# Cross-attention on one core: block fills spread over the slots, the bias moved from TensorE to GpSimd

## The diff under test

- Of the fills for a batch, three go out in each slot of the batch before it, at the end of SyncE's turn. Only the first batch is filled ahead of the loop, its high parts by ScalarE's queue and its low parts by SyncE's.
- The loads of `w_o`, of the first rows of x and of the three vectors go out inside the first slots.
- The bias is no longer a matmul into the output's PSUM bank. It is loaded to all 128 partitions, and GpSimd adds it to `x_raw` for each of the 64 tiles.
- The rows of the maxima lie at 0 to 7 and 64 to 71, the rest of `max_rows` and `select` is zero, and the two subtracting matmuls read 64 rows each.
- `c_raw` has a place for each of four groups and two chunks, and `c_lo` lies over it.
- At the start the low parts of `wv` are made by GpSimd, those of the first chunk of x by VectorE, and GpSimd sets the ones in `vbd_hi`; the second value product is done ahead of the loop.

```diff
--- before.py
+++ after.py
...
@@ -92,9 +93,12 @@
             wk_raw, _, ctx_raw = tiled(("wk_raw", "wk_hi_place", "ctx_raw"), fp32, raw)
         with ExitStack() as first:
             wk_lo, wk_hi, ctx_lo, ctx_hi, wv_hi = tiled(("wk_lo", "wk_hi", "ctx_lo", "ctx_hi", "wv_hi"), fp32r, first)
-        c_hi, c_lo = [None, None], [None, None]
+
+        c_hi, c_lo, c_raw = [None, None], [None, None], [None, None]
         for odd in range(2):
             c_hi[odd] = sb(f"c_hi{odd}", [P, G, CHUNK], fp32r)
+            with ExitStack() as raw:
+                c_raw[odd] = sb(f"c_raw{odd}", [P, G, CHUNK], fp32, raw)
             c_lo[odd] = sb(f"c_lo{odd}", [P, G, CHUNK], fp32r)
         z = sb("z", [P, 2, DM], fp32)
         y = sb("y", [P, 2, DM], fp32)
...
@@ -152,6 +155,21 @@
             first, col = 64 * half + 32 * head, (P + 64) * pair + DK * head
             return t[first:first + 32, s, :, col:col + DK].bitcast(fp32)
 
+        def fill_keys(queue, b, part, j):
+            t, bd = ((keys_hi, kbd_hi), (keys_lo, kbd_lo))[part]
+            queue.dma_start(key_blocks(bd, b % 2, j),
+                            t[DK * j:DK * (j + 1), b, :, :].bitcast(fp32).rearrange("p g (k i) -> p (g k) i", k=2)
+                            ).then_inc(kbd_filled[b % 2], 16)
+
+        def fill_values(queue, b, part, n):
+            half, head, pair = n // 4, n // 2 % 2, n % 2
+            t, bd = ((values_hi, vbd_hi), (values_lo, vbd_lo))[part]
+            first = KEYS * (b % 2) + 32 * half
+            queue.dma_start(value_blocks(bd, b % 2, half, head, pair),
+                            t[first:first + 32, b // 2, :].bitcast(fp32).rearrange(
+                                "p (g q d) -> p g q d", q=4, d=DK)[:, :, 2 * pair + head, :]
+                            ).then_inc(vbd_filled[b % 2], 16)
+
         block = ctx.enter_context(nc.Block())
 
...
                 sp.wait_ge(x_lo_done, u - KT + 1)
                 load_xT(u)
+
             sp.wait_ge(keys_zeroed, 2)
             sp.wait_ge(keys_lo_done, G)
-            fill_keys(0)
-            sp.wait_ge(bias_lo_done, 1)
-            sp.dma_start(max_rows[65:66, :].bitcast(fp32), inverse[65:66, :]).then_inc(bias_filled, 16)
-            sp.wait_ge(values_zeroed, 3)
+            for j in range(4):
+                fill_keys(sp, 0, 1, j)
+            sp.wait_ge(values_zeroed, 10)
...
-            for u in range(SPLIT_AHEAD, SPLIT_AHEAD + 3):
-                sp.wait_ge(x_lo_done, u - KT + 1)
-                load_xT(u)
+            for n in range(8):
+                fill_values(sp, 0, 1, n)
+
+            def late_loads(t):
+
+                if t == 0:
+                    for u in range(SPLIT_AHEAD, SPLIT_AHEAD + 3):
+                        sp.wait_ge(x_lo_done, u - KT + 1)
+                        load_xT(u)
+                if t < KT:
+                    load(wo_raw, t, woT_v, wo_loaded)
+                if t == 4:
+                    for row, src in ((bias_row, b_o), (gamma_row, gamma), (beta_row, beta)):
+                        sp.dma_start(row[:, :], src.partition_broadcast(P)).then_inc(gains_loaded, 16)
+                if t == 3:
+                    for s in range(2):
+                        sp.dma_start(x_raw[:, s, :], x[s * P:(s + 1) * P, :]).then_inc(x_loaded[s], 16)
+
+            def next_blocks(t):
+
+                b, r = t // PER_BATCH + 1, t % PER_BATCH
+                if b >= BATCHES:
+                    return
+                if r == 0:
+                    wait(sp, scores_done, t)
+                for f in range(3 * r, 3 * r + 3):
+                    if f == 8:
+                        wait(sp, c_product, PER_BATCH * (b - 1))
+                        sp.wait_ge(values_lo_done, b // 2 + 1)
+                    if f < 8:
+                        fill_keys(sp, b, f // 4, f % 4)
+                    else:
+                        fill_values(sp, b, (f - 8) // 8, (f - 8) % 8)
 
             for t in range(SLOTS + OUT_LAG + 2):
                 if t < SLOTS:
 
-                    wait(sp, max_turned_done, t + 1)
+                    sp.wait_ge(max_turned_done, t + 1)
                     wait(sp, shifted_done, t)
                     for pair in range(2):
-                        sp.dma_start(max_rows[32 * pair:32 * pair + 8, :].bitcast(fp32).rearrange(
+                        sp.dma_start(max_rows[64 * pair:64 * pair + 8, :].bitcast(fp32).rearrange(
                             "p (b j) -> p b j", j=32), max_turned[:, :]).then_inc(max_rows_filled, 16)
-                b = t // PER_BATCH + 1
-                if t % PER_BATCH == 0 and 2 <= b < BATCHES:
-                    sp.wait_ge(scores_done, t)
-                    fill_keys(b)
-                if t % PER_BATCH == 1 and 2 <= b < BATCHES:
-                    sp.wait_ge(c_product, t - 1)
-                    fill_values(b)
+                late_loads(t)
...
                     load_xT(u)
+                next_blocks(t)
...
@@ -327,29 +340,23 @@
                     pe.wait_ge(select_filled, 16 * 8)
                 pe.wait_ge(max_rows_filled, 32 * (n + 1))
                 for pair in range(2):
-                    rows = slice(32 * pair, 32 * pair + 8)
+                    rows = slice(64 * pair, 64 * (pair + 1))
                     mm = nc.tensor.matmul(ps_s[:, 2 * (n % 2) + pair, :], select[rows, :], max_rows[rows, :],
                                           start=False, stop=True, skip_group_check=True)
                 mm.then_inc(shifted_done, 1)
-
-            def start_output(i):
-                if i == 0:
-                    pe.wait_ge(bias_filled, 16)
-                    pe.wait_ge(consts_done, 2)
-                    pe.wait_ge(values_lo_done, 4)
-                wait(pe, z_done, i)
-                nc.tensor.matmul(ps_o[:, 0, :], select[64:66, :], max_rows[64:66, :], start=True, stop=False)
 
             def project_output(i):
                 c, t = divmod(i, G)
                 if i == 0:
                     pe.wait_ge(wo_lo_done, KT)
+                    pe.wait_ge(values_lo_done, 4)
+                wait(pe, z_done, i)
                 if t == 0:
                     pe.wait_ge(c_lo_done, G * (c + 1))
                 rows = slice(t * P, (t + 1) * P)
                 three_passes(ps_o[:, 0, :], [((c_hi[c % 2][:, k, rows], c_lo[c % 2][:, k, rows]),
                                               (wo_hi[:, k, :], wo_lo[:, k, :])) for k in range(KT)],
-                             first=False).then_inc(o_product, 1)
+                             ).then_inc(o_product, 1)
 
             def combine_values(n):
                 b, g = n // PER_BATCH, n % G
...
                 to_hi(keys_hi[:, :, g, :], ps_s[:, g, :].rearrange("p (b k) -> p b k", k=KEYS)).then_inc(keys_hi_done, 1)
+            act.wait_ge(keys_zeroed, 2)
+            act.wait_ge(keys_hi_done, G)
+            for j in range(2):
+                fill_keys(act, 0, 0, j)
             queries_to_hi(0)
-            act.wait_ge(bias_loaded, 16)
-            to_hi(max_rows[64:96, :], inverse[64:96, :]).then_inc(bias_hi_done, 1)
+            for j in range(2, 4):
+                fill_keys(act, 0, 0, j)
+            values_to_hi(0)
+            act.wait_ge(values_zeroed, 10)
+            act.wait_ge(values_hi_done, 1)
+            for n in range(4):
+                fill_values(act, 0, 0, n)
+            values_to_hi(1)
+            for n in range(4, 8):
+                fill_values(act, 0, 0, n)
             for u in range(KT, SPLIT_AHEAD):
                 split_x(u)
-            values_to_hi(0)
 
             for t in range(SLOTS + OUT_LAG + 2):
                 n = t - 2
                 if 0 <= n < SLOTS:
                     act.wait_ge(c_product, n + 1)
-                    if n == 0:
-                        act.wait_ge(bias_filled, 16)
                     wait(act, c_raw_done, n)
...
@@ -519,24 +532,15 @@
             for k in range(KT):
                 split_lo(wq_raw, wq_hi, wq_lo, k, wq_hi_done, wq_lo_done)
             for k in range(KT):
-                split_lo(wv_raw, wv_hi, wv_lo, k, wv_hi_done, wv_lo_done)
-            dve.wait_ge(values_zeroed, 2)
-            for half in range(2):
-                for head in range(2):
-                    first = 64 * half + 32 * head
-                    for s in range(2):
-                        last = nc.vector.memset(vbd_hi[first:first + 32, s, :, :].bitcast(fp32).rearrange(
-                            "p g (y c) -> p g y c", c=64)[:, :, 1:3, DK * head:DK * (head + 1)], 1.0)
-            last.then_inc(values_zeroed, 1)
-            dve.wait_ge(consts_done, 1)
-            nc.vector.memset(select[64:96, :].bitcast(fp32), 1.0).then_inc(consts_done, 1)
+                dve.wait_ge(x_hi_done, k + 1)
+                to_lo(x_lo[:, 0, k, :], xT_raw[:, k, :], x_hi[:, 0, k, :]).then_inc(x_lo_done, 1)
             for g in range(G):
                 dve.wait_ge(keys_hi_done, g + 1)
```

(84 more changed lines are left out.)

## The program it belongs to

```python
def reference(x, ctx, w_q, w_k, w_v, w_o, b_o, ln_gamma, ln_beta):
    # x (8, 1024, 512), ctx (8, 64, 512), all fp32; query = x, key = value = ctx
    Q = (x @ w_q.T).reshape(8, 1024, 16, 32).transpose(0, 2, 1, 3)
    K = (ctx @ w_k.T).reshape(8, 64, 16, 32).transpose(0, 2, 1, 3)
    V = (ctx @ w_v.T).reshape(8, 64, 16, 32).transpose(0, 2, 1, 3)
    scores = einsum('bhqd,bhkd->bhqk', Q, K) / sqrt(32)
    c = einsum('bhqk,bhkd->bhqd', softmax(scores), V)
    out = c.transpose(0, 2, 1, 3).reshape(8, 1024, 512) @ w_o.T + b_o
    z = out + x
    mu, var = mean(z, -1), mean((z - mu) ** 2, -1)
    return (z - mu) * rsqrt(var + 1e-5) * ln_gamma + ln_beta
```

## The kernel as it stood

| | us |
|---|---|
| median of 3 runs | 682.78 (680.63 to 684.13) |
| profiled execution, its own time | 681.96 |
| span of the profile | 680.2 |
| PE busy (88% of the span) | 598.6 |
| GpSimd (POOL) busy (70%) | 477.5 |
| VectorE (DVE) busy (70%) | 476.4 |
| ScalarE (ACT) busy (65%) | 443.5 |

### Its profile

One profiled execution on the slowest core, in us unless ns is written; L12 is line 12 of the kernel. 1 busy time (PEld: TensorE's weight loads), 2 busy tenths in 40 slices (PEclk: granted clock), 3 DMA queues, 4 the chain that ended last, 5 costly groups with the idle time before them and its releaser, 6 DMA issues.

```text
span 680.2 us, 8709 instructions
## 1 busy us (share of the span) xinstructions
PE 598.6 (88%) x2602; PEld 434.2 (64%) x2602; DVE 476.4 (70%) x872; ACT 443.5 (65%) x794; POOL 477.5 (70%) x326
## 2 busy tenths in 40 slices
PE   8461878979999799969999799969998999999875
PEld 7351656757777577747777577757775677777543
DVE  6622567857888588857887688857885788888545
ACT  7302687757777477757776677757775777777630
POOL 4200676858888588858887788858885888877660
PEclk9885999998999799989999799979999899999788
DMA  8512111232323423342223433233324332222322
GB/s 311 174 32 77 36 36 35 63 105 92 97 96 77 141 72 96 101 110 85 92 74 73 145 96 98 70 106 97 98 63 110 102 97 82 66 67 67 97 85 85
DMA packets 84223, 63.05 MB, mean 93 GB/s; under 512 B 56752, under 2 KB 56752, under 8 KB 84176
## 3 DMA queue, kind: packets, MB, share of 16 engines
q1 hardware_dynamic: 84176, 62.49, 30.8%
HBM read 39.39 MB, written 16.78 MB: 83 GB/s over the span
## 4 chain that ended last, share of the span: by engine, by line
PE 61%; SPq 22%; issue 4%; ACT 4%; DMA 4%; DVE 4%; POOL 1%; DVEq 0%
PE ps_q L267 21%; PE ps_o L267 20%; SPq L181 12%; PE ps_c L267 10%; PE ps_s L321 6%; SPq L170 4%; PE ps_s L331 4%; DMA max_rows<-max_turned 3%; SPq L234 2%; ACT probs L450 2%; SPq L163 1%; ACT inverse L457 1%; DMA wv_raw<-in_wvT 1%; SPq L249 1%; SPq L160 1%
## 5 line engine op out<-in xcount | busy, mean ns | idle before, releaser
L649 POOL TENSOR_TENSOR p_lo<-probs,p_hi 128x1024 fp32r<-128x1024 f32 x64 | 153.7, 2401 | 51.8 <-ACT p_hi L396 51.8
L657 POOL TENSOR_TENSOR y<-y,gamma_row 128x512 f32<-128x512 f32 x60 | 77.5, 1292 | 68.1 <-ACT y L487 67.9
L639 POOL TENSOR_TENSOR x_lo<-xT_raw,x_hi 128x512 fp32r<-128x512 f32 x64 | 82.9, 1298 | 51.0 <-ACT x_hi L396 51.0
L267 PE MATMUL ps_q<-x_hi,wq_lo 128*128 128x512 f32 x256 | 113.8, 445 | 0.0
L556 DVE STREAM_TRANSPOSE turned<-ps_s 128x1024 f32<-128x1024 f32 x64 | 79.8, 1247 | 46.1 <-PE ps_s L321 46.1
L267 PE MATMUL ps_o<-wo_hi,c_lo 128*128 128x512 f32 x256 | 103.8, 406 | 2.2 <-POOL c_lo L664 2.2
L267 PE MATMUL ps_q<-x_lo,wq_hi 128*128 128x512 f32 x256 | 105.7, 413 | 0.0
L267 PE MATMUL ps_q<-x_hi,wq_hi 128*128 128x512 f32 x256 | 105.3, 411 | 0.0
L267 PE MATMUL ps_o<-wo_hi,c_hi 128*128 128x512 f32 x256 | 102.4, 400 | 0.0
L267 PE MATMUL ps_o<-wo_lo,c_hi 128*128 128x512 f32 x256 | 102.3, 400 | 0.0
L444 ACT ACTIVATE inverse<-ps_c 64x512 f32<-64x512 f32 x64 | 38.1, 595 | 82.2 <-PE ps_c L267 82.0
(11 more groups left out here) (91 smaller groups left out, 1164.8 us busy)
## 6 DMA issues: line engine op xcount, KB each, us to landing
xT_raw<-in_xT SPq DMA_DIRECT2D x64, 256.0 KB, 3.1
x_raw<-in_x SPq DMA_DIRECT2D x64, 256.0 KB, 2.8
out<-y SPq DMA_DIRECT2D x64, 256.0 KB, 2.2
max_rows<-max_turned SPq DMA_DIRECT2D x128, 16.0 KB
ctx_raw<-in_ctxT SPq DMA_DIRECT2D x4, 256.0 KB, 3.9
wk_raw<-in_wkT SPq DMA_DIRECT2D x4, 256.0 KB, 4.5
wq_raw<-in_wqT SPq DMA_DIRECT2D x4, 256.0 KB, 5.5
wv_raw<-in_wvT SPq DMA_DIRECT2D x4, 256.0 KB, 6.7
```

Source lines behind the costliest of these rows:

```text
L267: mm = nc.tensor.matmul(dst, lhs, rhs, start=(first and n == 0), stop=(last and n == len(passes) - 1))
L639: nc.gpsimd.tensor_tensor(x_lo[:, c % 2, k, :], xT_raw[:, k, :], x_hi[:, c % 2, k, :].bitcast(fp32), ALU.subtract).then_inc(x_lo_done, 1)
L649: nc.gpsimd.tensor_tensor(p_lo[:, :, :], probs[:, :, :], p_hi[:, :, :].bitcast(fp32), ALU.subtract).then_inc(p_lo_done, 1)
L657: nc.gpsimd.tensor_tensor(y[:, s, :], y[:, s, :], gamma_row[:, :], ALU.mult).then_inc(scaled_done, 1)
```

## Forecast, written ahead of the run

Bounds: TensorE's gapless slots of 8.53 us and, between them, its waits for row maxima behind SyncE's fills. Sum: 682.8 - 28 (start) - 37 (stalls) + 18 (GpSimd) = 636 us, put at 634 for shrinking early slots, range 618 to 655.

## On the chip

The edit saved 9.1% of the run time.

The changed kernel takes 621.8 us (median of 4 runs, 620.57 to 622.29) against 683.45 us of the kernel before (median of 4 runs): ratio 0.9093, 95% interval 0.9049 to 0.9138. The span of its profile is 619.9 us, 60.3 us less than before.

A forecast was written before the change was run, and what follows sets the result against it.

The forecast's parts named there:

- Six stalls: TensorE's six later waits for the row maxima: 29 us of waiting plus 8 us of slower query products, about 37 us gained.
- The start: First copy of the maxima, behind about 20 fills instead of 48, goes out at about 33 instead of 60.45 us: 28 us gained.
- GpSimd becomes the limit: With the bias add, GpSimd's work makes 8.85 us, more than TensorE needs, so GpSimd sets the slot from the seventh on.
- The feared case: GpSimd's two waits for ScalarE stay in series with the add: 57 x 1.29 = 74 us lost, 692 us; held unlikely.
- what GpSimd's slot costs with the add in it: GpSimd's slot of 8.85 us against TensorE's 8.53 us, from the seventh slot on: 57 x 0.32 = 18 us lost.
- the early slots: A few early slots without output may shrink a little, taking the forecast from 636 to 634 us.
- The bias matmul takes no time of its own: On TensorE, the bias matmul between subtractions and query products takes no time of its own; its removal frees almost nothing.

## Afterwards

### Why the prediction was right on the direction and the size, and high by 12 us

The main cause of the 61.6 us is that small block fills no longer stand in SyncE's queue ahead of the copy of the row maxima. Spreading the fills of batches 2 to 7, three in a slot, gave 41.0 us when it was done alone in the kernel before (682.65 to 641.61 us). At the start the first subtraction moved from 65.04 to 34.72 us. The copy of the maxima that it waits for leaves 28.7 us earlier: 22.5 us of that are the fills, and three loads of x, that stood in front of it, and 6.3 us are maxima that are ready earlier.

- **Six stalls, said to be worth 37 us: right.** From the seventh subtraction to the last the kernel before took 526.5 us, which is 40.5 us more than its slots of 8.53 us alone would take; spreading these fills alone gave 41.0 us. The waits themselves were 29.1 us. The rest fits what TensorE loses behind each wait: 5 us at a granted clock of 0.61, 11.7 us for six as an estimate. The prediction had priced that at 8 us by the first query products after each stall (4.40 instead of 2.99 us).
- **The start, said to be worth 28 us: right.** It was 30.3 us. In the kernel before the maxima were ready at 37.97 us and their copy went out at 60.45 us, behind the fills; in the changed one they are ready at 31.69 us and the copy goes out at 31.72 us. With the second batch's 24 fills put back ahead of the loop the time rose by 15.9 us. The prediction counted about 20 fills ahead of the first copy; 12 are left on SyncE's queue, and another 12 went to ScalarE's. The maxima are ready 6.3 us earlier as VectorE starts the low parts of the keys at 17.85 instead of 23.15 us and half of the key fills are on ScalarE's queue. The part of ScalarE's queue and that of VectorE's order were read from the traces and not run on their own.
- **GpSimd becomes the limit: right.** With the add left out the time fell by 22.8 us to 599.0 us and the slot from 8.75 to 8.32 us. The feared case, both waits for ScalarE staying in series with the add and the slot growing by the whole 1.29 us, didn't come: in the middle of the run, from one `p_lo` to the next, GpSimd has next to no idle time between its instructions (0.07 us in 8.73).
- **The step that was mis-sized is what GpSimd's slot costs with the add in it, said to be 57 x 0.32 = 18 us over TensorE's 8.53 us; it was 8.5 us.** First, the slot was taken as 8.85 us, and it is 8.75 us. The sum started from 7.58 us of work, which is the old slot less its recorded idle times; but in a row without waits each instruction starts about 0.04 us before the one before it is recorded as ended, and a 128x512 operation takes about 1.25 us from start to start, not 1.29. Take 0.04 us off for each of the two waits that went, add 1.25, and the sum is 8.75 us. Second, only 49 of the 57 slots are GpSimd's. The three from the seventh on and the last five take 8.40 us or less, and are faster than before. TensorE's own slot fell by 0.21 us to 8.32 us, which the prediction set aside because GpSimd would hide it. Of the 12 us by which the forecast was high, 9.5 us are this term, 3.5 us the stalls and 2.3 us the start, and the early slots, forecast to shrink, take 4 us back.
- **The bias matmul takes no time of its own: right.** With the 8-row subtractions in place, the kernel took 614.15 us with it and 613.62 us without. Its two rows lay at 64 and 65, inside the second of the new 64-row tiles, so its removal made way for these, and they are the 0.21 us. From the last 64-row scores to the first 128-row query product it is 0.75 us through 8-row subtractions and 0.57 us through 64-row ones. The Trainium skill, in "TensorEngine Tiling (Array Packing)", section Key Properties, says that a change of tiling mode drains the engine; the traces agree in that the way with one change of tile size more takes 0.18 us longer.
- **The early slots, said to shrink by 2 us, grew by 2 us.** They now hold the loads of x, `w_o` and the second batch's fills, and the second value product has moved ahead of them. That alone doesn't explain it: with the bias matmul and the 8-row subtractions put back, and nearly the same loads in these slots, they took 49.9 us as in the kernel before, behind a first subtraction that came 3.2 us later. The cause stays open.

Whether the bias should have moved at all: with the bias matmul and the 8-row subtractions put back beside the spread fills the kernel took 614.15 us, 7.7 us less than the changed one. The add is a small loss in a change that gains by its queue order. The kernel that leaves the bias out and keeps the 64-row subtractions took 599.0 us, so a place for the bias that costs neither engine would be worth up to 15 us more; none was run.

An effect across parts: with the bulk fills put back into the changed kernel it took 651.92 us, 30.1 us more, and not 41. The wait that counts there is GpSimd's for the load of x behind the fills, 38.1 us instead of 7.8: the add needs that load, and GpSimd sets the slot. Bulk fills in a kernel without the add but with all the rest of the change were not run.

### What to carry to other kernels

A queue that issues in order is a resource with a price for each entry (0.64 us for a small fill here). Count what stands ahead of the transfer that the limiting engine waits for, and put the rest behind it in portions that fit one slot. Look also at when the data of that transfer is ready: once the queue is free by then, a shorter queue gains nothing. When work moves from a gapless engine to one with idle time, add its start-to-start times over a full slot first: if the sum passes the slot, the move sets a new limit, however little the moved work cost where it was.

### What the runs showed of the hardware that was not expected

- A matmul of two rows on a third row group, issued 0.01 us behind a pair of 8-row ones, costs nothing here: the slot is 8.53 us with and without it, and the next product starts 0.43 us behind the pair either way. Two 64-row subtractions instead of two 8-row ones make the slot 0.21 us shorter, though they read eight times the rows.
- GpSimd's two-input fp32 operation takes about 1.25 us from start to start for 512 elements a partition and 2.37 us for 1024, which is 2.19 ns for each further element. The Trainium skill, in "GPSIMD Engine Reference", section 3.1, has 4497 ns for an add of 2048 elements. The step of the trace carried on to 2048 elements gives 4.6 us, an estimate, which is within 3% of it; no run here has an operation of that length.
